# Sliding-window attention between two mixture-of-experts blocks: q and k turned by transposing DMA transfers on the SP queue, padded to 128 columns a head

**Trace summary.** The page is one execution under the profiler, slowest core; times in us unless marked ns, Lnnn a source line. Parts: engine busy times, 40 slices in busy tenths (PEclk is TensorE's granted clock), DMA queues, the critical chain, the costliest instruction groups (busy, mean ns, idle before and its releaser), DMA issues.

```text
span 623.9 us, 11660 instructions
## 1 busy us (share of the span) xinstructions
PE 486.1 (78%) x3083; PEld 317.0 (51%) x3083; DVE 350.4 (56%) x1826; ACT 314.7 (50%) x624; POOL 221.7 (36%) x265
## 2 busy tenths in 40 slices
PE   3554599999184889898888798898988836999980
PEld 2443266667133556565555555555555523766650
DVE  2576123343159777879779787578866442233330
ACT  3435044444144476776757668376766532444430
POOL 1577304445535040504215232143030331144563
PEclk9999999999676599999989999799999967999995
DMA  7811545554226000000000000000000012555520
GB/s 247 228 44 45 184 128 159 158 162 148 81 85 209 0 3 1 18 2 18 6 13 17 17 17 0 19 18 19 18 15 23 16 32 76 147 155 155 160 78 17
DMA packets 44832, 45.82 MB, mean 73 GB/s; under 512 B 4935, under 2 KB 34016, under 8 KB 44760
## 3 DMA queue, kind: packets, MB, share of 16 engines
q1 hardware_dynamic: 40184, 37.13, 19.8%
q0 software_dynamic: 4608, 8.22, 3.8%
HBM read 29.61 MB, written 19.17 MB: 78 GB/s over the span
## 4 chain that ended last, share of the span: by engine, by line
PE 43%; DVE 22%; issue 12%; POOL 6%; ACT 6%; DMA 6%; another core or an unknown queue 3%; SPq 1%; DVEq 0%; POOLq 0%; ACTq 0%
PE sc L603 9%; DVE junk L1189 7%; PE b L613 6%; PE b L772 4%; PE b L592 4%; POOL slots L1337 3%; PE sc L711 3%; PE b L683 2%; DMA rows<-slots 2%; ACT qT L1007 2%; POOL out L1358 2%; PE sc L737 2%; PE b L780 2%; PE sc L740 1%
## 5 line engine op out<-in xcount | busy, mean ns | idle before, releaser
L1189 DVE CUSTOM_DVE_ANT_0 junk<-sc,cht 128x256 bf16<-128x256 f32 (+1 forms) x256 | 82.2, 386 | 11.5 <-PE sc L711 10.5
L913 ACT ACTIVATE hT<-sc 128x320 f32<-128x320 f32 x128 | 56.0, 438 | 44.5 <-PE sc L603 32.1
L1337 POOL DMA_INDIRECT slots<-pay,slot_i x64 | 63.4, 990 | 38.5 <-issue 20.5
L1383 POOL COPY vaug<-vall 128x64 f32<-128x64 f32 (+1 forms) x32 | 7.8, 247 | 192.6 <-PE b L780 117.4
L603 PE MATMUL sc<-enT,w1s 128*128 128x320 f32 x256 | 74.8, 436 | 0.4 <-issue 0.4
L613 PE MATMUL b<-hT,w2s 128*128 128x320 f32 x256 | 73.8, 433 | 0.0
L772 PE MATMUL b<-probs,vaug 128*32 128x256 f32 x448 | 62.4, 394 | 0.0
L1358 POOL DMA_INDIRECT x<-yrow,ytok x40 | 38.9, 974 | 60.3 <-DVE yrow L1162 49.7
L1358 POOL DMA_INDIRECT out<-yrow,ytok x40 | 39.0, 976 | 57.0 <-DVE yrow L1162 46.1
L977 ACT ACTIVATE probs<-sc 128x1024 f32<-128x1024 f32 x48 | 49.1, 1023 | 19.9 <-PE sc L740 19.7
L603 PEld LDWEIGHTS sc<-enT,w1s 128*128 128x128 f32 x256 | 47.5, 190 | 21.0 <-issue 3.0
(11 more groups left out here) (142 smaller groups left out, 958.0 us busy)
## 6 DMA issues: line engine op xcount, KB each, us to landing
w1s<-in_L_ffn_w SPq DMA_DIRECT2D x32, 256.0 KB
w2s<-in_L_ffn_w SPq DMA_DIRECT2D x32, 256.0 KB
slots<-fresh SPq DMA_DIRECT2D x16, 330.0 KB, 5.0
rows<-slots SPq DMA_DIRECT2D x16, 330.0 KB
xall<-in_L_attn_x SPq DMA_DIRECT2D x8, 256.0 KB
xall<-x SPq DMA_DIRECT2D x8, 256.0 KB, 2.9
out<-xall SPq DMA_DIRECT2D x8, 256.0 KB, 2.3
slots<-pay,slot_i POOLq DMA_INDIRECT x64
```

The costliest lines, as they stand in the source:

```text
L913: nc.scalar.activation(hT[a][:, f, :], hid[f], ACT.Gelu_apprx_tanh).then_inc(e_gelu, 1)
L1189: ins = v.tensor_tensor_reduce(junk[:, H // 2 * h + i, lo:], sc[h][:, i // G, 2 * P * (i % G) + lo:2 * P * (i % G + 1)], tab16["window"][: ...
L1337: gp.indirect_dma_start(out=slots_d[phase], out_offset=bass.IndirectOffsetOnAxis(ap=slot_i[s][:, t:t + 1], axis=0), in_=pay[s][:, t, :], i ...
```

**Old kernel.**

- median of 3 runs: 631.73 us (628.56 to 634.72)
- profiled execution, its own time: 625.68 us
- its span, mean granted TensorE clock: 623.9 us, 0.927
- PE busy: 486.1 us, 78%
- VectorE (DVE) busy: 350.4 us, 56%
- ScalarE (ACT) busy: 314.7 us, 50%
- GpSimd (POOL) busy: 221.7 us, 36%
- DMA: 45.82 MB, mean 73 GB/s
- chain that ended last: PE 43%, DVE 22%, issue 12%, DMA 6%, POOL 6%, ACT 6%

**Reference program.**

```python
x = x + 0.5 * ffn(layernorm(x))      # top-1 of 16 experts, 320 slots each, gelu, 128 -> 512 -> 128
x = x + attention(layernorm(x))      # below
x = x + 0.5 * ffn(layernorm(x))

def attention(x):                    # 8 heads of 16 columns, 4 kv heads
    q, k, v = x @ Wq, x @ Wk, x @ Wv           # split into heads
    q, k = apply_rope(q), apply_rope(k)
    scores = einsum('bhtd,bhsd->bhts', q, k) * SCALE
    qp = einsum('bht,hd', q[..., :3], head_dirs); kp = ...   # the same of k
    scores += head_scales * (qp[..., :, None] * kp[..., None, :])
    allowed = (j <= i) & ((j < 4) | (j >= i - 127))          # 4 sinks, window of 128
    attn = softmax(where(allowed, scores, -inf))
    return einsum('bhts,bhsd->bhtd', attn, v).reshape(B, T, C) @ Wo
```

**Patch.**

`qs` and `ks` become 128 columns a head: GpSimd sets them to zero once, and to one in the three columns of `ks` that belong to the kv head (96 + 3j), so that the ones now reach `kT` with each transfer. SP, in a loop over the tiles, issues one transposing transfer of 128 x 1024 bfloat16 values for q and one of 128 x 512 for k, and also writes the sequences of the output, one sequence later than their last addition. The turns on TensorE and the two copies of ScalarE are gone; the first four keys of a sequence are kept apart in `kS`, which ScalarE copies once a sequence. VectorE's `stack` waits for the transfers of the sequence before.

```diff
-        qs = sb("qs", [P, TB, H, KR], BF16)
-        ks = sb("ks", [P, TB, KV, KR], BF16)
-        qT = sb("qT", [KR + MR, KV, G, TB, P], BF16)
-        kT = sb("kT", [KR + MR, KV, TB, P], BF16)
+        qs = sb("qs", [P, TB, H, P], BF16)
+        ks = sb("ks", [P, TB, KV, P], BF16)
+        qT = sb("qT", [P, KV, G, TB, P], BF16)
+        kT = sb("kT", [P, KV, TB, P], BF16)
+        kS = sb("kS", [KR, KV, SINKS], BF16)
...
-            for b in range(B):
-
-                sp.wait_ge(x_added, TB * (b + 1))
-                sp.dma_start(out_b[b], xall[:, TB * b:TB * (b + 1), :]).then_inc(out_written, 16)
+            sp.wait_ge(padded, 2)
+
+            def step(b):
+                for t in range(TB):
+                    d = b * TB + t + 2
+                    bd, td = b + (t + 2) // TB, (t + 2) % TB
+                    if has(d, TILES):
+                        wait_apart(sp, a_stacked, bd * 2 + (td // 2 + 1))
+                        if td == 0:
+                            wait_apart(sp, k_sink, bd)
+                        if not isinstance(d, int) or d:
+                            wait_apart(sp, q_in, d * 16)
+
+                        wait_apart(sp, st_ready, (d - 3) * 2)
+                        sp.dma_start_transpose(qT[:, :, :, td, :].rearrange("r k g q -> r (k g) q"), qs[:, td].rearrange("p h c -> p (h c)")).then_inc(q_in, 16)
+                        wait_apart(sp, k_in, d * 16)
+
+                        wait_apart(sp, st_ready, (d - 2) * 2)
+                        sp.dma_start_transpose(kT[:, :, td, :], ks[:, td].rearrange("p h c -> p (h c)")).then_inc(k_in, 16)
+                    if t == 3 and has(b - 1, B):
+                        sp.wait_ge(x_added, b * TB)
+                        sp.dma_start(out_b[bass.ds(b - 1, 1)].rearrange("b p t d -> (b p) t d"), tiles((b - 1) * TB, TB)).then_inc(out_written, 16)
+
+            sweep(sp, step, -3, A_LO, A_HI, B + 2)
...
-            def turn_q(n, t, bb, b, d):
-                pe.wait_ge(a_stacked, bb * 2 + (t // 2 + 1))
-                bank4.take(pe, b, q_copied, lambda b: b * TB + d + 1)
-                for h in range(H):
-                    last = turn(b4h[0:KR, P * h:P * (h + 1)], qs[:, t, h, :], identb)
-                last.then_inc(q_turned, 1)
-
-            def turn_k(n, t, b, d):
-                bank4.take(pe, b, k_copied, lambda b: b * TB + d + 1)
-                for j in range(KV):
-                    last = turn(b4h[0:KR, P * j:P * (j + 1)], ks[:, t, j, :], identb)
-                last.then_inc(k_turned, 1)
-
             def scores(n, t):
 
-                pe.wait_ge(k_copied, n + 1)
+                wait_apart(pe, q_in, n * 16 + 16)
+                wait_apart(pe, k_in, n * 16 + 16)
...
-                    if has(d, TILES):
-                        act.wait_ge(q_turned, d + 1)
-                        nc.scalar.copy(qT[0:KR, :, :, td, :].rearrange("r k g q -> r (k g) q"),
-                                       b4h[0:KR, :].rearrange("r (h q) -> r h q", h=H)).then_inc(q_copied, 1)
...
-                        if h == 0 and has(d, TILES):
-                            act.wait_ge(k_turned, d + 1)
-                            nc.scalar.copy(kT[0:KR, :, td, :], b4h[0:KR, 0:KV * P].rearrange("r (k q) -> r k q", k=KV)).then_inc(k_copied, 1)
+                        if h == 0 and t == 3 and has(b + 1, B):
+                            wait_apart(act, k_in, (b + 1) * (16 * TB) + 16)
+
+                            wait_apart(act, sink_ready, (b + 1) * ST)
+                            nc.scalar.copy(kS[:], kT[0:KR, :, 0, 0:SINKS]).then_inc(k_sink, 1)
...
-                wait(dve, k_turned, (bb - 1) * TB + 2 * half + 2)
+                wait_apart(dve, q_in, (bb - 1) * (16 * TB) + (2 * half + 2) * 16)
+                wait_apart(dve, k_in, (bb - 1) * (16 * TB) + (2 * half + 2) * 16)
...
+            gp.memset(qs[:].rearrange("p t h c -> p (t h c)"), 0.0).then_inc(padded, 1)
+            link(gp.memset(ks[:].rearrange("p t h c -> p (t h c)"), 0.0))
+            for j in range(KV):
+                ins = gp.memset(ks[:, :, j, KR + 3 * j:KR + 3 * j + 3], 1.0)
+            ins.then_inc(padded, 1)
```

More of the change, by code:

```diff
@@ L99, in constants @@
         o += c
-    rows = np.zeros((MR, KV, T), np.float32)
-    for r in range(MR):
-        rows[r, r // 3] = 1.0
     fresh = np.zeros((P, PC, ROW), np.float32)
@@ L106, in constants @@
     return (np.concatenate(list(tabs.values()), 1), at, np.concatenate(list(tabs16.values()), 1).astype(bf16), ath,
-            rows.astype(bf16), fresh)
+            fresh)
 class Count:
@@ L154, in macaron @@
 def macaron(nc, x, Wq, Wk, Wv, Wo, head_scales, head_dirs, gate_w, w1, w2, out):
-    cf, at, ch, ath, kr_ones, fresh_rows = constants()
+    cf, at, ch, ath, fresh_rows = constants()
     cf_d = nc.inline_tensor(cf, "tables")
     ch_d = nc.inline_tensor(ch, "tables16")
-    ones_d = nc.inline_tensor(kr_ones, "max_rows")
     fresh_d = nc.inline_tensor(fresh_rows, "fresh_rows")
-    cf_d, ch_d, ones_d, fresh_d = (a.ap() if hasattr(a, "ap") and callable(a.ap) else a for a in (cf_d, ch_d, ones_d, fresh_d))
+    cf_d, ch_d, fresh_d = (a.ap() if hasattr(a, "ap") and callable(a.ap) else a for a in (cf_d, ch_d, fresh_d))
     slots_d = [nc.dram_tensor(f"slots{i}", (E * CAP, ROW), F32, kind="Internal").ap() for i in range(2)]
@@ L280, in macaron @@
         yps = [b6[:, 0:CAP], b7[:, 0:CAP]]
-        b4h = b4[:, :].bitcast(BF16)
         b6h = b6[:, :].bitcast(BF16)
@@ L343, in macaron @@
         a_vsink = sem("a_vsink")
[L345 to L348, removed]
+        padded = sem("padded")
+        q_in = sem("q_in")
+        k_in = sem("k_in")
+        k_sink = sem("k_sink")
         v_copied = sem("v_copied")
@@ L369, in macaron @@
         x_added = sem("x_added")
-        N_WEIGHTS = 7
+        N_WEIGHTS = 6
         ST = TB - 1
@@ L470, in _ @@
             sp.dma_start(hs4[:, :], head_scales.unsqueeze(0).to_broadcast([P, H])).then_inc(weights_in, 16)
-            sp.dma_start(kT[KR:KR + MR].rearrange("r k t p -> r k (t p)"), ones_d).then_inc(weights_in, 16)
             def experts(phase):
@@ L716, in sink_scores @@
             def sink_scores(t, b):
+                if t == 1:
+                    pe.wait_ge(k_sink, b + 1)
                 bank7.take(pe, b, ps_diff, lambda b: b * ST + t)
@@ L722, in sink_scores @@
                 for h in range(H):
-                    last = mm(cols[:, h, :], qT[0:KR, h // G, h % G, t, :], kT[0:KR, h // G, 0, 0:SINKS],
+                    last = mm(cols[:, h, :], qT[0:KR, h // G, h % G, t, :], kS[:, h // G, :],
                               start=(t > 1 and h == 0), stop=(h == H - 1), skip_group_check=True)
@@ L739, in turned_scores @@
                     for kb in range(lo, 2):
-                        last = mm(bank[:, kb], kT[:, j, t - 1 + kb, :], qT[:, j, :, t, :], start=False, stop=(kb == 1), skip_group_check=True)
+                        last = mm(bank[:, kb], kT[0:KR + MR, j, t - 1 + kb, :], qT[0:KR + MR, j, :, t, :], start=False, stop=(kb == 1), skip_group_check=True)
                 last.then_inc(st_ready, 1)
@@ L814, in step @@
                         turn_sinks(te, be, b)
-                    if has(d, TILES):
-                        turn_q(d, td, bd, b, t + 2)
                     if has(f, TILES):
@@ L822, in step @@
                         values(e, te, 0, be)
-                    if has(d, TILES):
-                        turn_k(d, td, b, t + 2)
                     if has(k, TILES):
@@ L1225, in bend @@
                 v.tensor_tensor(rest[:], roped[:], part1[:], ALU.subtract).then_inc(a_bent, 1)
-            q5 = qs[:].rearrange("p t h (s d) -> p t h s d", s=NP)
-            k5 = ks[:].rearrange("p t h (s d) -> p t h s d", s=NP)
+            q5 = qs[:, :, :, 0:KR].rearrange("p t h (s d) -> p t h s d", s=NP)
+            k5 = ks[:, :, :, 0:KR].rearrange("p t h (s d) -> p t h s d", s=NP)
             def stack(bb, half):
```

**Outcome.** The kernel now needs 1.5% more time.

Over 10 runs the changed kernel took 641.65 us (635.42 to 651.59), beside 630.83 us (622.9 to 634.72) of the kernel before: a ratio of 1.015, 95% interval 1.0092 to 1.0208. It is 1.5% slower, where 618 us had been forecast. The ratios and their intervals here use undisturbed runs alone, so they can differ a little from a quotient of two medians.

A forecast was written before the change was run, and what follows sets the result against it. The prediction took in-order, nearly full TensorE (215.69 of 245 us busy) to bound attention, with VectorE's 7.3 us a tile limiting the gain. It summed 631.7 - 26 + 12 to about 618 us, range 600 to 690 us.

The forecast's parts named there:

- The late start: Start of attention: first transposing transfer queues on SP behind eight fills of slots, delaying the first tile some 12 us.
- the gain: Attention tiles: work off TensorE and ScalarE saves 0.8 to 1.1 us a tile, about 26 us over 28 tiles.
- the transfers would be hidden: Attention tiles after the start: both transfers take under 6 us, inside the tile, issued about a tile ahead of use.
- The forecast's way to a slower kernel: Attention: transposing pair at half rate, 11.6 us a tile, 77 us more, some 715 us; any slowdown over 1%: 0.37.

**Why the prediction was wrong.**

**The late start was forecast, and was the main cause.** The first transposing transfer was said to stand behind eight fills of slots and to delay the first tile by some 12 us. SP issued the fills from 190.81 to 197.34 us and the first turn of q only at 197.44 us; the first scores came at 203.07 us instead of 192.69 us, 10.4 us late. The first copy of a tile's maxima came 7.8 us late, out of 12.3 us by which the two profiled spans differ. With the fills spread over sequence 0 and nothing else changed, the kernel took 631.42 us instead of 641.65 us, and its ratio to the kernel before fell from 1.015 to 1.0069. More than half of the loss is this by every reading: 7.8 of 12.3 us by the traces, 8.4 of 10.8 us by the medians, some 5 of 9.5 us by the ratios.

**The step that failed is the gain: "PE is in order and nearly full, so I count 0.8 to 1.1 us a tile", 26 us in all.** TensorE's busy share of 88% was read as the pace. With the turns and copies left out of the kernel before, and no transfers in their place, four runs had a median of 627.5 us beside 629.0 us, and the lowest took 620.5 us; with the copies left out and the turns kept, the kernel took 626.0 us beside 634.9 us. So the removed work was worth 1.5 to 9 us by the medians, and at most 16 us by the interval of the second (ratio 0.9751 to 0.9906). Its hold on the pace was small: of the 286.5 us of 31 tile steps, the chain of the kernel before spent 16 us on turns and copies. In a step at the full clock VectorE's eight maxima, the split of the maximum, the division and the addition stand on the chain, with TensorE's projections and scores between them. The turns of q ran while TensorE would have waited for the maxima, and ScalarE's copies while it would have waited for scores: its wait ahead of the larger exponentials grew from 13.4 to 50.0 us in 240 us of the main stretch. At the full clock the four tiles of sequence 1 took 34.76 us instead of 35.15 us, 0.1 us a tile, and the last three steps 22.87 us instead of 24.34 us, 0.5 us a step.

**What little was gained went to the clock, as far as the traces show.** In the main stretch of 245 us the granted clock was 0.90 after the change and 0.97 before, a mean of stretches at 2.4 and at 1.2 GHz, with TensorE busy 207 us instead of 216 us. Sequences 2 to 5, where the clock was lower than before, took 6.8 us longer. With the fills late, twelve turns a tile that nobody reads lifted the clock of the stretch from 0.94 to 0.97 and lowered the median from 631.4 to 626.8 us, although they are pure extra work. The Trainium skill, "TensorE: Matmul & The Clock Gate", Part 1, says that activity of the matmul array is what releases its throttle, and that idleness brings it back; these runs agree. Without the late fills the same turns gave 641.8 us, no visible gain, in four runs that spread over 16 us, so the size of this part is not settled.

**That the transfers would be hidden was right.** They land in 2.4 us for the four blocks of k, and TensorE waited 1.0 us in all for one between 240 and 480 us. Added to the kernel before, into tiles that nobody reads, they moved it by a ratio of 1.0011 (0.9954 to 1.0067). The forecast's way to a slower kernel, transfers at half the ordinary rate that pace the stage, did not happen (its terms, 631.7, 77 and 12 us, add up to 721 us, not to the 715 us given). The Trainium skill, "VectorE: DVE Perf Modes", section "The three transpose paths", gives 1309 ns for one block of 128 x 128 by DMA. Worked out from it as an estimate, four blocks one after another would take 5.2 us; the 2.4 us measured do not support adding it up by block.

**What to carry to other kernels.**

Before counting work that leaves a busy engine as time, follow the chain through one period at the full clock, and ask whether that work stands on it or in a wait that will be there anyway; leaving the work out altogether, with nothing in its place, soon shows about how much there is to gain (about, for the clock moves with it). When a queue that only prefetched becomes part of a stage's chain, look at all it issues just ahead of the first use, and move what has time. A matmul that fills a hole may be worth keeping for the clock.

**What was not expected.**

- A pair of transposing transfers of 256 KB and 128 KB a tile, 32 times, beside a full pipeline costs nothing that can be seen, though it raises the hardware queue's packets from 40184 to 91384 in the kernel before with the transfers added.
- Issuing alone takes much of SP's time: about 0.8 us for each fill of 330 KB (6.53 us for eight) and 1.2 to 1.3 us for most transposing transfers (2.55 us for the first), one after the other.
- ScalarE's stall at the head of each turn of the attention loop was 2.9 us before, 3.9 us after, 4.3 us with the copies left out and no transfers, and 3.1 us with the transfers added to the old kernel, so it does not go with the traffic. Nor does it go with the missing copies alone: with turns and copies both left out it was 3.2 us, and where the copies are kept ScalarE waits once more, 1.3 us ahead of the copy of q behind the 2.9 us. What ScalarE waits for there, the profile does not show, and no run was made on it.
